# First loads in smaller parts over both queues, x laid out chunk by chunk, and GpSimd's low halves of the first weights in another order

## The chip, the cores and the metric

The kernel runs on 1 core of one Trainium2 chip. The metric is the device time of one execution in microseconds. TensorE multiplies matrices into PSUM; VectorE (DVE), ScalarE (ACT) and GpSimd (POOL) work elementwise; SyncE (SP) and the queue of ScalarE issue the DMAs that bring inputs from device memory into SBUF.

## The reference

One transformer block in float32, with x of 1 x 1024 x 256: linear attention with 16 query heads and 4 key/value heads of 128, then a ternary gated feed-forward block. Cut to what matters:

```python
q, k, v = x @ Wq.T, x @ Wk.T, x @ Wv.T          # (1024, 2048), (1024, 512), (1024, 512)
q = q * cos + rotate_half(q) * sin               # the same for k
qf, kf = elu(q) + 1, elu(k) + 1
state_t = sum over s <= t of kf_s v_s^T;  z_t = sum over s <= t of kf_s
attn_t = (qf_t @ state_t) / (qf_t . z_t + 1e-6)
x1 = layernorm(x + attn @ Wo.T)
out = layernorm(x1 + (silu(x1 @ w1q.T) * (x1 @ w3q.T)) @ w2q.T)   # w1q, w3q, w2q: ternary of w1, w3, w2
```

## The kernel before

The 1024 positions are cut into 8 chunks of 128, two of which are a pair (4 pairs). Per pair the projection has 5 units: unit 0 is k, units 1 to 4 are the four groups of q heads. The weight pieces are called K, Q0, Q1, Q2, V, Q3 (each 512 KB: 2 halves of 128 rows, index k, by 512 columns) and 6 to 9 for the output projection. The attention runs in 32 slots of one chunk and one group each.

Precision is kept by splitting: a float32 operand is written as a high half (ScalarE copies it, rounded, into `w_hi` or `xc_hi`) and a low half (operand minus high half, into `w_lo` or `xc_lo`). A split product (line 451) takes three matmuls at the fast rate. The low halves of the weights come from GpSimd in `split_weight` (line 1522), in the order that its program lists; each adds one to the semaphore `g_w`, and the table `BY_POOL` (line 291) says which count stands for which piece, so that `wait_split` waits for the right number. SyncE waits in the same way before it loads pieces 7, 8 and 9 into the places where Q1, Q2 and Q3 lay unsplit.

Nothing is split yet when the kernel starts. So units 0 and 1 of the first pair and the first two chunks of v use the unsplit operands, in slower matmuls (`project_raw`, line 427, 32 matmuls of 128 columns, each recorded as two passes; `project_v_raw`, line 463). The order on TensorE is: 7 matmuls on a tile of ones (line 758, the warm-up), `project_raw(0)` (K), `project_raw(1)` (Q0), `project_v_raw` twice, then unit 2 in split form, which needs both halves of Q1, then slot 0 with unit 3 (Q2), and so on. `project_raw(0)` goes chunk by chunk (c), half by half (k), head by head (h).

What it reads is loaded first: the first pair of x, transposed, in one DMA of 256 KB (`load_xt(0)`, SP), the two row halves of K in one DMA of 256 KB each (`load_first_k`: half 0 on ScalarE's queue, half 1 on SP's), then the cos/sin tables on ScalarE's queue and the 512 KB pieces on SP's. Each queue issues its DMAs in the order of its program.

ScalarE splits x and K, Q0, Q1, and later swaps halves of a unit for the rotation (`first_q_swap`, `swap_halves`); VectorE and GpSimd multiply by the tables (GpSimd: `first_q_times_sin`, `times_sin`), VectorE adds (`rotated`), ScalarE takes exp, VectorE makes the feature (`feature`).

Of the kernel before, what the change touches and what calls it, by code (L numbers as in the profile page):

```python
# [7 lines left out]
P = 128  # L8
F32 = mybir.dt.float32
# [40 lines left out]
def build(nc, x_seq, x_t, wk_t, w_in, wo_t, w1_t, w3_t, w13_t, w2_t, w2_rest, masks, tables, out):  # L50
    with ExitStack() as ctx:
# [137 lines left out]
        s_x = sem("x_loaded")  # L189
        s_k = [sem(f"first_weight_half_loaded{i}") for i in range(KT)]  # L190
        s_w = [sem(f"weight_slot_loaded{i}") for i in range(7)]
# [114 lines left out]
        def loaded(eng, i):  # L306
            if i == K:
                for k in range(KT):
                    eng.wait_ge(s_k[k], 16)
                return  # L310
            eng.wait_ge(s_w[SLOT[i]], 32 if i in (7, 8, 9) else 16)
# [41 lines left out]
        def _(sp):  # L353
# [11 lines left out]

            load_xt(0)
            load_first_k(sp, 1)
            for i in (Q0, Q1, V, Q2):
                load_piece(i)
# [46 lines left out]
        def _(pe):  # L416
            def project_raw(u):
                pe.wait_ge(s_xt[0], 16)
                if u:
                    loaded(pe, Q0)  # L420
                for c in range(2):
                    for k in range(KT):
                        if u == 0 and c == 0:
                            pe.wait_ge(s_k[k], 16)
                        for h in range(REP):

                            last = nc.tensor.matmul(chunk_ps(u, c)[:, h, :],  # L427
                                                    raw_piece(PIECE_OF_UNIT[u])[:, k, h * P:(h + 1) * P],
                                                    xt[0][:, k, chunk_of(c)], start=(k == 0 and h == 0),
                                                    stop=k == KT - 1, skip_group_check=True)  # L430
                    last.then_inc(p_u if c else p_u0[u], 1)

            def project(u, a):
                pair, r = divmod(u, UNITS)
                if a == 0:
                    pe.wait_ge(a_x, pair + 1)
                    pe.wait_ge(v_x, pair + 1)
# [18 lines left out]
            def project_v_raw(chunk):  # L456
                pair, c = divmod(chunk, 2)
                loaded(pe, V)
                if chunk == 2:
                    pe.wait_ge(a_v, 1)  # L460
                    pe.wait_ge(s_xt[1], 16)
                for k in range(KT):
                    last = nc.tensor.matmul(v_ps(chunk), xt[pair][:, k, c * P:(c + 1) * P], raw_piece(V)[:, k, :],  # L463
                                            start=(k == 0), stop=(k == KT - 1))
                last.then_inc(p_v, 1)

            def project_v(chunk):
                pair, c = divmod(chunk, 2)
                if c:
                    pe.wait_ge(a_kn, 2 * pair + 2)  # L470
                    if chunk == 3:
                        wait_split(pe, V)
                else:
                    pe.wait_ge(a_x, pair + 1)
                    pe.wait_ge(v_x, pair + 1)
                    pe.wait_ge(a_v, chunk)
# [315 lines left out]
        def _(act):  # L792
            def copy(out_ap, in_ap):
                return nc.scalar.activation(out_ap, in_ap, ACT.Copy)  # L794

            def split_x(pair):
                act.wait_ge(s_xt[pair % 2], 16 * (pair // 2 + 1))
                if pair >= 2:
                    act.wait_ge(p_u, unit(pair - 2, 4) + 1)
                    act.wait_ge(p_v, 2 * pair - 2)  # L800
                copy(xc_hi[pair % 2][:, :, :], xt[pair % 2][:, :, :]).then_inc(a_x, 1)
# [196 lines left out]


            load_first_k(act, 0)  # L1000
            load_tables(act, 0)
            split_x(0)
            split_weight(K)
# [45 lines left out]
        @block.vector  # L1049
        def _(dve):  # L1050
            def split_x(pair):
                dve.wait_ge(a_x, pair + 1)
                nc.vector.tensor_tensor(xc_lo[pair % 2][:, :, :], xt[pair % 2][:, :, :],
# [406 lines left out]
            nc.vector.memset(wsum[:, :], 0.0).then_inc(v_set, 1)  # L1460
            split_x(0)
            first_k_times_sin(0)
# [55 lines left out]
        def _(pool):  # L1518
# [157 lines left out]
```

## Time and profile before

| what | value |
|---|---|
| median of 3 runs | 268.38 us (267.84 to 268.69) |
| the profiled execution's own time | 268.31 us |
| its span, first to last instruction | 266.5 us |
| busy: PE, DVE, ACT, POOL | 97%, 79%, 55%, 50% |
| chain that ended last, share on PE | 93% |
| device memory read, written | 10.73 MB, 1.05 MB |

The span leaves 1.8 us of the execution's time outside. A row of the time line gives the start and the length of a group of instructions; in brackets stands how long the engine sat idle before the first of them, and what ended it. A matmul's recorded length is that of its way through the array; how fast matmuls follow each other is read from the count and the starts.

### The profile page before, as it was taken

The page shows a single profiled execution, that of the slowest core. Times are in us where ns is not written, and L with a number is a line of the kernel's source. Part 1 is how long each engine was busy: PE and PEld are TensorE (multiplying, and loading weights), DVE is VectorE, ACT ScalarE, POOL GpSimd, SP SyncE. Part 2 cuts the span into 40 slices and gives each one's busy share as a digit, 9 for nine tenths or more (in the row PEclk, how much of TensorE's full clock was granted, in tenths as well). Part 3 has the DMA queues.
Part 4 walks back from the last instruction along what each step waited for, and adds up shares of the span by engine and source line. Part 5 has one row for each costly group of instructions (what it writes and reads, how often), then busy time and mean ns, then how long its engine had stood idle before and what let it go on. Part 6 is the DMA issues. An engine that isn't in the chain of part 4 may idle for free.

```text
span 266.5 us, 5237 instructions
## 1 busy us (share of the span) xinstructions
PE 258.9 (97%) x1996; PEld 244.4 (92%) x1996; DVE 210.4 (79%) x390; ACT 146.7 (55%) x216; POOL 131.9 (50%) x89
## 2 busy tenths in 40 slices
PE   8999999989999999999999999999999999999992
PEld 7968888979999999999999999999999999999881
DVE  2876969998865979978949699899978859557565
ACT  4695777547454846392833554736264474434751
POOL 0896676704583264448525455194655416213452
PEclk9999999999999999999999999999999999999996
DMA  7944000503900010000000000000000000100102
GB/s 263 405 141 157 0 2 1 160 0 102 333 17 2 0 42 1 2 0 2 0 0 2 1 2 0 5 0 0 2 0 2 0 2 0 41 2 0 43 0 79
DMA packets 5796, 12.10 MB, mean 45 GB/s; under 512 B 546, under 2 KB 2572, under 8 KB 5772
## 3 DMA queue, kind: packets, MB, share of 16 engines
q1 hardware_dynamic: 5340, 11.12, 12.0%
q10 hardware_dynamic: 432, 0.66, 0.7%
q8 instruction: 16, 0.26, 0.4%
q14 instruction: 8, 0.07, 0.1%
HBM read 10.73 MB, written 1.05 MB: 44 GB/s over the span
## 4 chain that ended last, share of the span: by engine, by line
PE 93%; DVE 2%; ACT 2%; issue 1%; POOL 1%; POOLq 0%; ACTq 0%; DVEq 0%
PE ps L451 19%; PE ps L599 16%; PE ps L551 10%; PE ps L553 9%; PE ps L641 6%; PE ps L532 6%; PE ps L572 5%; PE ps L427 3%; PE ps L667 3%; PE ps L481 3%; PE ps L557 2%; PE ps L515 2%; PE ps L463 2%; PE ps L502 1%; PE ps L581 1%
## 5 line engine op out<-in xcount | busy, mean ns | idle before, releaser
L1540 POOL TENSOR_TENSOR by_sin<-by_sin,cos_sin 128x1024 f32<-128x1024 f32 x18 | 43.9, 2439 | 48.9 <-ACT by_sin L794 48.9
L794 ACT ACTIVATE by_sin<-ps 64x1024 f32<-64x1024 f32 (+1 forms) x40 | 39.1, 978 | 30.5 <-PE ps L451 29.6
L1545 POOL TENSOR_TENSOR q_lo<-qf,q_hi 128x512 fp32r<-128x512 f32 x24 | 36.2, 1510 | 30.0 <-ACT q_hi L794 30.0
L553 PE MATMUL ps<-state,qf 128*128 128x129 f32 x224 | 43.3, 275 | 0.0
L451 PE MATMUL ps<-xc_lo,w_hi 128*128 128x256 f32 x144 | 42.9, 298 | 0.0
L451 PE MATMUL ps<-xc_hi,w_lo 128*128 128x256 f32 x144 | 40.6, 282 | 0.0
L451 PE MATMUL ps<-xc_hi,w_hi 128*128 128x256 f32 x144 | 40.6, 282 | 0.0
L1069 DVE TENSOR_TENSOR by_cos<-ps,cos_sin 128x1024 f32<-128x1024 f32 x18 | 22.0, 1222 | 17.9 <-ACT by_sin L794 17.7
L553 PEld LDWEIGHTS ps<-state,qf 128*128 128x128 f32 x224 | 34.0, 192 | 0.0
L599 PE MATMUL ps<-wo_hi,at_lo 128*128 128x256 f32 x116 | 32.9, 284 | 1.0 <-DVE at_lo L1162 1.0
L599 PE MATMUL ps<-wo_lo,at_hi 128*128 128x256 f32 x116 | 32.7, 282 | 0.0
L599 PE MATMUL ps<-wo_hi,at_hi 128*128 128x256 f32 x116 | 32.6, 281 | 0.0
L1573 POOL TENSOR_TENSOR w_hi<-by_cos,w_hi 128x256 fp32r<-128x256 f32 x20 | 14.7, 743 | 34.1 <-ACT w_hi L794 34.1
L451 PEld LDWEIGHTS ps<-xc_lo,w_hi 128*128 128x128 f32 x144 | 27.3, 189 | 3.1 <-issue 2.1
L451 PEld LDWEIGHTS ps<-xc_hi,w_hi 128*128 128x128 f32 x144 | 27.3, 190 | 1.9 <-issue 1.1
L1076 DVE SCALAR_TENSOR_TENSOR by_cos<-by_cos,by_sin 128x1024 f32<-128x1024 f32 x18 | 27.0, 1502 | 1.8 <-POOL by_sin L1540 1.8
L844 ACT ACTIVATE qf<-by_cos,neg_one 128x1024 f32<-128x1024 f32 x15 | 17.3, 1152 | 19.5 <-PE ps L557 13.7
L451 PEld LDWEIGHTS ps<-xc_hi,w_lo 128*128 128x128 f32 x144 | 27.3, 190 | 0.0
L1162 DVE TENSOR_TENSOR at_lo<-ps,at_hi 128x512 fp32r<-128x512 f32 x29 | 19.8, 684 | 7.2 <-ACT at_hi L794 7.2
L794 ACT ACTIVATE at_hi<-ps 128x512 fp32r<-128x512 f32 x29 | 17.2, 592 | 14.9 <-PE ps L572 14.7
L551 PE MATMUL ps<-raw,probs 128*128 128x129 f32 x128 | 24.8, 275 | 0.0
L599 PEld LDWEIGHTS ps<-wo_hi,at_lo 128*128 128x128 f32 x116 | 21.8, 188 | 1.3 <-DVE at_lo L1162 1.2
(159 smaller groups left out, 669.4 us busy)
## 6 DMA issues: line engine op xcount, KB each, us to landing
raw_ffn<-wo_t SPq DMA_DIRECT2D x4, 512.0 KB, 3.3
raw_ffn<-w_t SPq DMA_DIRECT2D x3, 640.0 KB, 4.6
raw_ffn<-w_in SPq DMA_DIRECT2D x3, 512.0 KB, 7.7
xt<-x_t SPq DMA_DIRECT2D x4, 256.0 KB, 6.5
raw<-w_in SPq DMA_DIRECT2D x2, 512.0 KB, 6.1
x_all<-x_seq SPq DMA_DIRECT2D x2, 512.0 KB, 6.4
out<-x_all SPq DMA_DIRECT2D x7, 128.0 KB, 1.7
cos_sin<-tables SPq DMA_DIRECT2D x3, 256.0 KB, 4.5
```

The costliest lines, as they stand in the source:

```text
L451: last = nc.tensor.matmul(dst[:, h, :], wp[:, k, h * P:(h + 1) * P], xp[:, k, :], start=(k == 0 and m == 0), stop=(k == KT - 1 and m == 2))
L532: last = nc.tensor.matmul(score_ps, kp, qp, start=(m == 0), stop=(m == 2))
L551: last = nc.tensor.matmul(o, probs[:, h * P:(h + 1) * P], values, start=True, stop=chunk == 0)
L553: last = nc.tensor.matmul(o, qf[(GROUPS * pair + g) % 2][:, h, c * P:(c + 1) * P], state[:, g, 0:VW], start=False, stop=True)
L599: last = nc.tensor.matmul(y_ps[:, c, :], ap[:, h * P:(h + 1) * P], wp[:, hh, :], start=(hh == 0 and m == 0 and c == 0), stop=(hh == HEADS ...
L794: return nc.scalar.activation(out_ap, in_ap, ACT.Copy)
L844: nc.scalar.activation(dst, by_cos[u % 2][:, :, :], ACT.Exp, bias=neg_one[:, :]).then_inc(a_ex, 1)
L1069: nc.vector.tensor_tensor(by_cos[u % 2][:, :, :], unit_ps(u), table(pair, 0), ALU.mult).then_inc(v_cos, 1)
L1076: nc.vector.scalar_tensor_tensor(by_cos[u % 2][:, :, :].rearrange(flat), by_cos[u % 2][:, :, :].rearrange(flat), 1.0, by_sin[u % 2][:, :, ...
L1162: nc.vector.tensor_tensor(lo, at_ps, hi.bitcast(F32), ALU.subtract).then_inc(v_al, 1)
L1540: nc.gpsimd.tensor_tensor(by_sin[u % 2][:, :, :], by_sin[u % 2][:, :, :], sin, ALU.mult).then_inc(g_sin, 1)
L1545: nc.gpsimd.tensor_tensor(q_lo[n % 2][:, :, :], qf[(GROUPS * pair + g) % 2][:, :, c * P:(c + 1) * P], q_hi[n % 2][:, :, :].bitcast(F32), A ...
```

## The change

It touches three things.

1. The first loads. The first pair of x comes in two DMAs of 128 KB, one per chunk (`load_first_x`), each with a semaphore of its own, and its layout in memory and in SBUF is chunk by chunk (`xt_first`, a view of the same tile `xt[0]`). K comes in three parts: the two column halves of row half 0 (128 KB each) and row half 1 (256 KB). SP issues x chunk 0, part 1, x chunk 1; ScalarE's queue issues part 0, part 2, then the tables. TensorE waits for each part just before the matmul that reads it.
2. The split of x for the first pair is done in two instructions per engine instead of one; the counts `a_x` and `v_x` are one higher from then on.
3. GpSimd makes the low half of Q1 before that of Q0, both `first_q_times_sin` before that of Q0, and that of Q3 after `times_sin(2)` and after VectorE's third `rotated`.

```diff
+        xt_first = xt[0][:, :, :].rearrange("p k t -> p (k t)").rearrange("p (c k t) -> p c k t", c=2, k=KT)
...
-        BY_POOL = [K, Q0, Q1, Q2, Q3, 7, 8, 9]
+        BY_POOL = [K, Q1, Q0, Q2, Q3, 7, 8, 9]
...
-        def load_first_k(eng, k):
-            eng.dma_start(raw_piece(K)[:, k, :], rows(wk_t, k)).then_inc(s_k[k], 16)
+        def load_first_k(eng, part):
+            k, cols = [(0, slice(0, GW // 2)), (0, slice(GW // 2, GW)), (1, slice(0, GW))][part]
+            eng.dma_start(raw_piece(K)[:, k, cols], rows(wk_t, k)[:, cols]).then_inc(s_k[part], 16)
+
+        def load_first_x(eng, c):
+            eng.dma_start(xt_first[:, c, :, :], rows(x_t, 0)[:, c * DM:(c + 1) * DM].rearrange("p (k t) -> p k t", k=KT)
+                          ).then_inc(s_xt[0] if c else s_x0, 16)
...
             def project_raw(u):
-                pe.wait_ge(s_xt[0], 16)
                 if u:
                     loaded(pe, Q0)
                 for c in range(2):
+                    if u == 0:
+                        pe.wait_ge(s_xt[0] if c else s_x0, 16)
                     for k in range(KT):
-                        if u == 0 and c == 0:
-                            pe.wait_ge(s_k[k], 16)
                         for h in range(REP):
+                            if u == 0 and c == 0 and (k == 0 and h % 2 == 0 or k and h == 0):
+                                pe.wait_ge(s_k[2 * k + h // 2], 16)
...
+            def split_first_x(c):
+                act.wait_ge(s_xt[0] if c else s_x0, 16)
+                copy(xc_hi[0][:, :, chunk_of(c)], xt_first[:, c, :, :]).then_inc(a_x, 1)
...
             split_weight(K)
+            split_weight(Q1)
+            first_q_times_sin(0)
+            first_q_times_sin(1)
             split_weight(Q0)
-            first_q_times_sin(0)
-            split_weight(Q1)
-            first_q_times_sin(1)
             split_weight(Q2)
+            times_sin(2)
+
+            pool.wait_ge(v_ro, 3)
             split_weight(Q3)
-            times_sin(2)
```

What is issued first on the two queues, before: SP's first rows, in which `xt0` is the transposed x of the first pair, `raw` holds K, Q0 and V unsplit, and `raw_ffn` the other pieces.

```order
L360 DMA xt0<-x_t 128x512
L346 DMA raw<-wk_t 128x512
L357 DMA raw<-w_in 128x1024
L357 DMA raw_ffn<-w_in 128x1024
L370 DMA const<-masks 128x256
```

The same queue in the changed kernel. One DMA more stands ahead of Q0, and the bytes ahead of it are the same.

```order
L354 DMA xt0<-x_t 128x256
L351 DMA raw<-wk_t 128x256
L354 DMA xt0<-x_t 128x256
L366 DMA raw<-w_in 128x1024
L366 DMA raw_ffn<-w_in 128x1024
```

ScalarE at its start, before: its two DMAs, the table load, the split of x and those of K and Q0.

```order
L346 DMA raw<-wk_t 128x512
L349 DMA cos_sin0<-tables 128x512
L794 ACT_TABLE_LOAD
L794 ACTIVATE xc_hi0<-xt0 128x512 [waits xt_loaded0]
L794 ACTIVATE w_hi<-raw 128x1024 [waits first_weight_half_loaded1,first_weight_half_loaded0]
L794 ACTIVATE w_hi<-raw 128x1024 [waits weight_slot_loaded1]
```

And in the changed kernel. The tables are issued third, and the split of K stands behind that of x chunk 1.

```order
L351 DMA raw<-wk_t 128x256
L351 DMA raw<-wk_t 128x512
L358 DMA cos_sin0<-tables 128x512
L806 ACT_TABLE_LOAD
L806 ACTIVATE xc_hi0<-xt0 128x2x128 [waits first_x_chunk_loaded]
L806 ACTIVATE xc_hi0<-xt0 128x2x128 [waits xt_loaded0]
L806 ACTIVATE w_hi<-raw 128x1024 [waits first_weight_part_loaded2,first_weight_part_loaded1,first_weight_part_loaded0]
L806 ACTIVATE w_hi<-raw 128x1024 [waits weight_slot_loaded1]
```

GpSimd from its first low half on, before: `w_lo<-raw` x2 is K and Q0, `w_lo<-raw_ffn` Q1, Q2, Q3.

```order
L1522 TENSOR_TENSOR w_lo<-raw,w_hi 128x1024 [waits weight_high_split] x2
L1532 TENSOR_TENSOR by_sin1<-by_sin1,cos_sin0 128x4x128 [waits cos_sin_loaded0,first_q_chunk_swapped]
L1522 TENSOR_TENSOR w_lo<-raw_ffn,w_hi 128x1024 [waits weight_high_split]
L1532 TENSOR_TENSOR by_sin1<-by_sin1,cos_sin0 128x4x128 [waits unit_halves_swapped]
L1522 TENSOR_TENSOR w_lo<-raw_ffn,w_hi 128x1024 [waits weight_high_split] x2
L1540 TENSOR_TENSOR by_sin0<-by_sin0,cos_sin0 128x1024 [waits cos_sin_loaded0,unit_halves_swapped]
```

And in the changed kernel. Q1 has moved ahead of the first sine product, Q0 behind the second, and Q3 behind the whole of unit 2's, with a wait for VectorE.

```order
L1546 TENSOR_TENSOR w_lo<-raw,w_hi 128x1024 [waits weight_high_split]
L1546 TENSOR_TENSOR w_lo<-raw_ffn,w_hi 128x1024 [waits weight_high_split]
L1556 TENSOR_TENSOR by_sin1<-by_sin1,cos_sin0 128x4x128 [waits cos_sin_loaded0,first_q_chunk_swapped]
L1556 TENSOR_TENSOR by_sin1<-by_sin1,cos_sin0 128x4x128 [waits unit_halves_swapped]
L1546 TENSOR_TENSOR w_lo<-raw,w_hi 128x1024 [waits weight_high_split]
L1546 TENSOR_TENSOR w_lo<-raw_ffn,w_hi 128x1024 [waits weight_high_split]
L1564 TENSOR_TENSOR by_sin0<-by_sin0,cos_sin0 128x1024 [waits cos_sin_loaded0,unit_halves_swapped]
L1546 TENSOR_TENSOR w_lo<-raw_ffn,w_hi 128x1024 [waits weight_high_split,unit_rotated]
```

## Rows read from the trace of the kernel before

**Rows 1.** The page: shares of the span, and the granted clock in 40 slices.

```profile
PE 258.9 (97%) x1996; PEld 244.4 (92%) x1996; DVE 210.4 (79%) x390; ACT 146.7 (55%) x216; POOL 131.9 (50%) x89
...
PEclk9999999999999999999999999999999999999996
```

**Rows 2.** The chain in order of time, 0 to 60 us: start, length, what.

```profile
1.05 3.36 PE ps L758 x14
...
4.45 8.27 PE ps L427 x64
...
29.85 0.86 PE ps L515 x2
...
48.52 1.03 ACT by_sin L794
```

**Rows 3.** Time line of 0 to 30 us, the first users of the loads.

```profile
4.42 8.11 PEld L427 LDWEIGHTS ps<-xt,raw 128*128 128x128 f32 x64 [0.31 <-DMA xt<-x_t]
...
5.57 1.06 ACT L794 ACTIVATE w_hi<-raw 128x1024 fp32r<-128x1024 f32 x1 [0.78 <-DMA raw<-wk_t]
...
6.71 4.68 POOL L1522 TENSOR_TENSOR w_lo<-raw,w_hi 128x1024 fp32r<-128x1024 f32 x2 [6.26 <-ACT w_hi L794]
...
7.39 1.39 DVE L1100 TENSOR_TENSOR by_sin<-ps,cos_sin 64x512 f32<-64x512 f32 x2 [1.88 <-PE ps L427]
```

**Rows 4.** Passes by line: count, ns min/median/max, first and last start.

```profile
L758 PE MATMUL ps<-ones x14: 421/421/579, 1.1 to 4.0; 128*128 128x128 f32 x14
...
L427 PE MATMUL ps<-xt,raw x7: 421/421/552, 4.5 to 5.9; 128*128 128x128 f32 x7
...
L427 PE MATMUL ps<-xt,raw x16: 275/275/288, 6.3 to 8.0; 128*128 128x128 f32 x16
```

**Rows 5.** The first DMA issues: count, KB, us from issue to landing.

```profile
xt<-x_t SPq DMA_DIRECT2D x1, 256.0 KB, 3.4
raw<-wk_t ACTq DMA_DIRECT2D x1, 256.0 KB, 3.6
cos_sin<-tables ACTq DMA_DIRECT2D x1, 256.0 KB, 4.5
raw<-wk_t SPq DMA_DIRECT2D x1, 256.0 KB, 4.3
```

**Rows 6.** DMA queues from 2.38 to 2.9 us, then 10.15 to 10.4 (masks, 1 KB packets).

```profile
q1 hardware_dynamic: 45, 0.09, 46.5%
q10 hardware_dynamic: 31, 0.06, 41.2%
...
q1 hardware_dynamic: 95, 0.10, 110.7%
```

**Rows 7.** Time line of 0 to 30 us, low halves and their users.

```profile
12.75 1.20 ACT L794 ACTIVATE by_sin<-ps 64x512 f32<-64x512 f32 x2 [0.56 <-PE ps L427]
...
13.50 2.36 POOL L1522 TENSOR_TENSOR w_lo<-raw_ffn,w_hi 128x1024 fp32r<-128x1024 f32 x1
...
15.82 1.30 POOL L1532 TENSOR_TENSOR by_sin<-by_sin,cos_sin 128x512 f32<-128x512 f32 x1
...
15.98 0.19 PEld L451 LDWEIGHTS ps<-xc_lo,w_hi 128*128 128x128 f32 x1 [0.66 <-issue]
...
17.07 4.76 POOL L1522 TENSOR_TENSOR w_lo<-raw_ffn,w_hi 128x1024 fp32r<-128x1024 f32 x2
...
20.58 0.19 PEld L451 LDWEIGHTS ps<-xc_lo,w_hi 128*128 128x128 f32 x1
...
24.29 1.23 DVE L1076 SCALAR_TENSOR_TENSOR by_cos<-by_cos,by_sin 128x1024 f32<-128x1024 f32 x1 [1.83 <-POOL by_sin L1540]
...
27.11 1.22 DVE L1087 SCALAR_TENSOR_TENSOR qf<-qf,by_cos 128x1024 f32<-128x1024 f32 x1
```

**Rows 8.** Time line from 40 us on: the same two kinds of instruction.

```profile
40.81 1.75 DVE L1087 SCALAR_TENSOR_TENSOR qf<-qf,by_cos 128x1024 f32<-128x1024 f32 x1
...
45.93 3.36 POOL L1522 TENSOR_TENSOR wo_lo<-raw_ffn,wo_hi 128x1024 fp32r<-128x1024 f32 x1
```

More of the change, by code:

```diff
@@ L189, in build @@
         s_x = sem("x_loaded")
-        s_k = [sem(f"first_weight_half_loaded{i}") for i in range(KT)]
+        s_x0 = sem("first_x_chunk_loaded")
+        s_k = [sem(f"first_weight_part_loaded{i}") for i in range(3)]
         s_w = [sem(f"weight_slot_loaded{i}") for i in range(7)]
@@ L307, in loaded @@
             if i == K:
-                for k in range(KT):
-                    eng.wait_ge(s_k[k], 16)
+                for part in range(3):
+                    eng.wait_ge(s_k[part], 16)
                 return
@@ L421, in project_raw @@
                 for c in range(2):
+                    if u == 0:
+                        pe.wait_ge(s_xt[0] if c else s_x0, 16)
                     for k in range(KT):
-                        if u == 0 and c == 0:
-                            pe.wait_ge(s_k[k], 16)
                         for h in range(REP):
+                            if u == 0 and c == 0 and (k == 0 and h % 2 == 0 or k and h == 0):
+                                pe.wait_ge(s_k[2 * k + h // 2], 16)
                             last = nc.tensor.matmul(chunk_ps(u, c)[:, h, :],
                                                     raw_piece(PIECE_OF_UNIT[u])[:, k, h * P:(h + 1) * P],
-                                                    xt[0][:, k, chunk_of(c)], start=(k == 0 and h == 0),
+                                                    xt_first[:, c, k, :], start=(k == 0 and h == 0),
                                                     stop=k == KT - 1, skip_group_check=True)
@@ L435, in project @@
                 if a == 0:
-                    pe.wait_ge(a_x, pair + 1)
-                    pe.wait_ge(v_x, pair + 1)
+                    pe.wait_ge(a_x, pair + 2)
+                    pe.wait_ge(v_x, pair + 2)
                     if u == 3:
@@ L462, in project_v_raw @@
                 for k in range(KT):
-                    last = nc.tensor.matmul(v_ps(chunk), xt[pair][:, k, c * P:(c + 1) * P], raw_piece(V)[:, k, :],
+                    x = xt[pair][:, k, chunk_of(c)] if pair else xt_first[:, c, k, :]
+                    last = nc.tensor.matmul(v_ps(chunk), x, raw_piece(V)[:, k, :],
                                             start=(k == 0), stop=(k == KT - 1))
@@ L473, in project_v @@
                 else:
-                    pe.wait_ge(a_x, pair + 1)
-                    pe.wait_ge(v_x, pair + 1)
+                    pe.wait_ge(a_x, pair + 2)
+                    pe.wait_ge(v_x, pair + 2)
                     pe.wait_ge(a_v, chunk)
@@ L1000, in _ @@
             load_first_k(act, 0)
+            load_first_k(act, 2)
             load_tables(act, 0)
-            split_x(0)
+            split_first_x(0)
+            split_first_x(1)
             split_weight(K)
@@ L1050, in _, with split_first_x @@
         def _(dve):
+            def split_first_x(c):
+                dve.wait_ge(a_x, c + 1)
+                nc.vector.tensor_tensor(xc_lo[0][:, :, chunk_of(c)], xt_first[:, c, :, :],
+                                        xc_hi[0][:, :, chunk_of(c)].bitcast(F32), ALU.subtract).then_inc(v_x, 1)
             def split_x(pair):
-                dve.wait_ge(a_x, pair + 1)
+                dve.wait_ge(a_x, pair + 2)
                 nc.vector.tensor_tensor(xc_lo[pair % 2][:, :, :], xt[pair % 2][:, :, :],
@@ L1460, in _ @@
             nc.vector.memset(wsum[:, :], 0.0).then_inc(v_set, 1)
-            split_x(0)
+            split_first_x(0)
+            split_first_x(1)
             first_k_times_sin(0)
@@ L1660 @@
         "x_seq": lay(side(x)),
-        "x_t": lay(np.concatenate([side(x.T[:, i * PT:(i + 1) * PT]) for i in range(PAIRS)])),
+        "x_t": lay(np.concatenate([np.concatenate([side(x.T[:, i * P:(i + 1) * P]) for i in range(2)], 1)]
+                                  + [side(x.T[:, i * PT:(i + 1) * PT]) for i in range(1, PAIRS)])),
         "wk_t": lay(wk), "w_in": lay(np.concatenate([side(a) for a in (q[0], q[1], q[2], wv, q[3])])),
```

3 lines of the change are left out of this document (2 added, 1 removed).

## The prediction

> **What bounds the kernel now.** I read the page's shares first: TensorE (PE) is busy in 97% of the span, no other engine above 79% [rows 1]. Then the chain of waits in order of time: from 1.05 us on it is PE work almost without a break, and the first place where it leaves PE after the start is at 48.5 us, where ScalarE begins on what PE has just finished [rows 2]. So two things count: when PE begins its real work, and whether a new wait puts a hole into it. A shift at the start goes through, since the first stall (48.5 us) is itself timed by PE.
>
> The start is in the time line. The warm-up's 14 passes start from 1.1 to 4.0 us, and the first load of weights for line 427 at 4.42, after 0.31 us of idle time ended by a DMA [rows 3, 4]. The landings agree: x at 0.74 + 3.4 = 4.1 us, the first half of K at 0.75 + 3.6 = 4.35 [rows 5] (0.74 and 0.75 are when the two queues issue first). The warm-up's passes start 13 steps in 2.8 us, so 0.21 us apart, and the next one could have started at about 4.0. PE thus loses about **0.4 us** to the loads.
>
> What these 0.4 us are worth is a second question. From 4.5 to 5.9 us line 427's passes take 421 ns and start 0.21 us apart, like the warm-up's; from 6.3 us on they take 275 ns and start (8.0 - 6.3) / 15 = 0.11 us apart [rows 4]. The granted-clock row shows the top tenth throughout [rows 1], but these lengths and steps are those of the lower level (1.2 GHz) up to about 6.3 us and of the higher (2.4 GHz) after. The rise came 5.2 us after PE's first matmul. Work moved into the slow stretch counts half.
>
> **The change, part by part.**
>
> *x chunk 0 and K part 0.* 256 KB must land where 512 KB had to. Both queues deliver side by side: from 2.38 to 2.9 us 45 packets of SP's queue and 31 of ScalarE's [rows 6]. The masks' 1 KB packets show that small packets keep the engines full: 95 in 0.25 us, 0.10 MB, so about 400 GB/s [rows 6]. 256 KB fewer ahead are then 256 KB / 400 GB/s = 0.65 us: K part 0 lands at 4.35 - 0.65 = 3.7 us. The other end is that only half of it is saved, 4.0 us. From landing to PE's first pass went 4.42 - 4.35 = 0.1 us, so PE starts between 4.0 (the warm-up's end binds) and 4.1. I take 4.0: **0.4 us earlier**, 0.3 at the other end.
>
> *Its worth.* If the clock rises at 6.3 us again, PE has 2.3 us at the low level ahead of it instead of 1.9, and is ahead by 0.4 / 0.21 = 2 passes, worth 2 x 0.11 = **0.2 us**. If the rise came at or before PE's start, all 0.4 us would count.
>
> *The parts behind.* By bytes, K part 1 has to land with 128 KB more on its own queue and as much on the other: about 3.7 + 0.65 = 4.35 us; PE wants it after four slow passes, 4.0 + 0.85 = 4.85. Half 1 of K: about 4.8 (5.5 before, 1.18 + 4.3); wanted after eight, at 5.7. x chunk 1 is the third issue on its queue: 5.2 to 5.6 us; PE wants it after 16 passes, at 6.8. Cover of 0.5, 0.9 and 1.2 us; no stall. The tables go from second to third on ScalarE's queue: 5.7 us before (1.18 + 4.5), now between 5.7 and 6.4, since at most 256 KB more come ahead; VectorE wants them at 7.39 - 0.2 = 7.2 [rows 3, 5].
>
> *The splits on ScalarE.* The split of K started at 5.57 us; it now stands behind the second split of x, which starts at 5.2 to 5.6 and takes half of an instruction of about 0.6 us. So it starts at 5.6 to 6.0 and GpSimd's low half of K at 6.7 to 7.1, against 6.71 [rows 3]. It ends at 9.1 to 9.5 (4.68 / 2 = 2.34 each). The splits of K, Q0 and Q1 on ScalarE take 1.06 us each; from 6.0 on that is 9.2 us, so Q1's high half is there when GpSimd is done with K. Cost nothing; two additional instructions per engine lie in idle time.
>
> *Q1's low half earlier.* Before, it ended at 13.50 + 2.36 = 15.86 us, and PE's weight load for unit 2 came at 15.98 after 0.66 us of idle time [rows 7]. With PE 0.2 us earlier this would have been on the edge. Now it runs 9.5 to 11.8, ahead of the first sine product, which started at 12.27 before and can start at 12.0. The weight load is pulled ahead of the matmuls again: a gain of **0.05 us**, between 0 (the matmuls of line 463 were back to back) and 0.1.
>
> *Q0, Q2.* The second sine product starts when ScalarE's swap ends, 12.75 + 1.20 - 0.2 = 13.8 us (ScalarE had waited for PE there), and takes 1.30 [rows 7]. Then Q0's low half, 15.1 to 17.5, and Q2's, to 19.8 (2 x 2.36). Unit 3 wants Q2 at 20.58 - 0.25 = 20.3 [rows 7]; it was ready at 19.45 before. Cover shrinks from 1.1 to **0.5 us**: the tightest new place. Q0's is wanted only by the next pair's units.
>
> *Q3.* It moves from 19.4 to 21.8 us to behind VectorE's third `rotated`. In exchange the sine product of unit 2 no longer waits for it, and VectorE, idle 1.83 us there, is done about 0.6 us sooner, at 24.9 [rows 7]. Q3's low half then runs to 27.3, beside VectorE's `feature` at 27.11. Beside GpSimd that instruction took 1.75 us instead of 1.22 [rows 7, 8], so at most 0.5 us, and its result is wanted at 29.85 (the scores of slot 2), 1.5 us after its end [rows 2, 7]. PE wants Q3's low half after those scores too. Piece 9's load, which waits for it on SP, goes out at 27.4 instead of 21.9; behind it stands only a load that waits for the scores of slot 4, and ScalarE wants piece 9 in slot 3. Worth 0 to PE.
>
> **Sum.** 0.2 + 0.05 = 0.25 us. Against the profiled execution's own time, 268.31 (span 266.5), that gives 268.06; the median of the runs, 268.38, stands 0.07 above it and gives 268.13. I forecast **268.1 us**. The three runs differ by 0.85 us.
>
> **The rivals.**
>
> *The clock gives more.* If the rise comes before PE's start in some executions, or sooner because the 0.4 us hole is gone, the nine slow passes cost 9 x 0.10 = 0.9 us less, and the 0.4 us count in full: 268.4 - 1.3 = 267.1; with the first alone 268.0 - 0.1 = 267.9. For it: the runs' own spread, which the loads hardly make. Against: the rise came at 6.3 us in this trace although PE had worked since 1.05. The Trainium skill (TensorE: Matmul & The Clock Gate, Part 1) says that the number of matmuls before the rise differs from run to run of one kernel. One execution here cannot show it.
>
> *The parts come too late.* Were ScalarE's queue served only after SP's x chunk 0 and K part 1, K part 0 would land 128 KB / 400 GB/s = 0.3 us later, at 4.0 to 4.1, PE would start at 4.2, and only 0.1 + 0.05 us would be left: 268.2. The alternation from 2.38 us on, 45 to 31, speaks against it [rows 6]. The Trainium skill (DMA: Bandwidth & Descriptors, Queues, rings and completion order) has each engine take 9 to 17 descriptors from one queue before it turns to the other, which would be this case; with 8 packets per engine and part the trace does not agree. The end of this case is no change, 268.4.
>
> *GpSimd is late with Q2.* A low half takes 2.36 us where VectorE is light, but 3.36 in the row at 45.93 [rows 8]. From 15.1 us on two of them have to end by 20.3: it decides at 2.6 us each. With 3.36 each the second ends at 21.8, PE stalls 1.5 us ahead of unit 3, and with the 0.25 gained the time is 268.4 + 1.25 = 269.6. Against: in this very stretch, with VectorE as busy, all five took 2.34 to 2.38 [rows 3, 7].
>
> **How the numbers follow.** Forecast (0.1 to 0.4 us gained) 0.62; parts too late or nothing gained 0.16; more from the clock 0.15, of which half is beyond 0.8 us; Q2 late 0.07. The range holds the forecast, the no-change case with the runs' noise and most of the clock case: 267.3 to 268.8. A measurement can tell about 0.3% or 0.8 us from no change. The clock case in part (0.08) and noise (0.08) give faster 0.16; slower 0.07 (Q2 late); the same 0.77.
>
> **What would show it.** Right: line 427 begins at 4.0 to 4.1 us with no DMA named before it, the low level ends near 6.3, line 451 starts at about 15.75, Q1's low half ends before 12.5, Q2's before 20.3, and the first stall stays near 48.3. Wrong: idle time on PE ended by `raw<-wk_t` or `xt<-x_t`, a stall before unit 3 ended by `w_lo`, or a rise of the clock well before or after 6.3 us.

## The result, and the profile after

The changed kernel takes 268.93 us (268.73 to 269.38, 7 runs) against 268.12 us (267.59 to 268.69, 7 runs) for the kernel before on the same chip: a ratio of 1.0038, with a 95% interval of 1.0025 to 1.0051. It is slower by 0.8 us, outside the predicted range of 267.3 to 268.8. The profiled execution took 269.37 us with a span of 267.5; before these were 268.31 and 266.5. Medians below count every execution, and ratios leave out the slow ones: one of 432.7 us in tables_from_sp, and three of the kernel before in that session.

The start went as forecast. The weight loads and passes of the changed kernel's line 438 (427 before), with start, length, operation, and in brackets the idle time and what ended it:

```profile
3.99 2.28 PEld L438 LDWEIGHTS ps<-xt,raw 128*128 128x128 f32 x16
7.38 5.63 PEld L438 LDWEIGHTS ps<-xt,raw 128*128 128x128 f32 x48 [1.10 <-DMA xt<-x_t]
```

PE loads its first weights at 3.99 us instead of 4.42 [rows 3], with no wait named. Sixteen passes later it stands still until 7.38, for x chunk 1. That chunk was to land at 5.2 to 5.6 us. The first DMA issues (count, size of each, median us from issue to landing), which answer to [rows 5]:

```profile
xt<-x_t SPq DMA_DIRECT2D x2, 128.0 KB, 4.2
raw<-wk_t ACTq DMA_DIRECT2D x1, 256.0 KB, 3.6
cos_sin<-tables ACTq DMA_DIRECT2D x1, 256.0 KB, 7.3
raw<-wk_t ACTq DMA_DIRECT2D x1, 128.0 KB, 2.8
raw<-wk_t SPq DMA_DIRECT2D x1, 128.0 KB, 3.2
```

The three parts of K came as computed or sooner: part 0 at 0.74 + 2.8 = 3.5 us, part 1 at 1.17 + 3.2 = 4.4, half 1 at 1.18 + 3.6 = 4.8. The tables needed 7.3 us from issue to landing where they had needed 4.5. The chain in order of time shows what that did. Its columns are start, length, what:

```profile
1.66 7.34 DMA cos_sin<-tables
9.10 0.69 DVE by_sin L1123
9.81 0.70 DVE by_sin L1123
...
19.80 0.69 ACT ps L844
20.51 0.70 DVE qf L1155
21.34 0.63 PE ps L514 x4
21.97 2.87 PE ps L462 x24
```

Before, the chain up to here was PE work alone. Now it is the tables until 9.00 us, then VectorE's first sine product at 9.10 (7.39 before [rows 3]), the rotation and the exp of the first units, and the feature for which PE waits before the last part of slot 0. Unit 3 follows at 21.97. The same rows of the chain before:

```profile
16.15 2.96 PE ps L451 x24
19.11 0.86 PE ps L515 x2
19.98 0.87 PE ps L502 x8
20.85 2.87 PE ps L451 x24
```

So unit 3 is 1.12 us later, and the span 1.0 us longer. Behind unit 3 nothing differs: the first stall after the start, ScalarE's row after what PE has finished, is at 49.65 instead of 48.52 [rows 2], and it has the same parts.

The 1.12 us divide on PE's own time line. The first matmuls of slot 0 start at 19.34 us (18.95 before), so the hole before x chunk 1 had left 0.39 us behind. The other 0.73 come between the two halves of slot 0, where PE waits for VectorE:

```profile
19.34 1.02 PE L527 MATMUL ps<-qf,x_all 128*128 128x512 f32 x2
20.20 0.60 PE L514 MATMUL ps<-const,x_all 128*128 128x128 f32 x4
21.34 0.63 PE L514 MATMUL ps<-const,x_all 128*128 128x128 f32 x4 [0.55 <-DVE qf L1155]
```

Why x chunk 1 and the tables were late is in the windows. Columns: window, PEclk, busy share and count of PE, PEld, DVE, ACT, POOL, PEclk of the window, busy share of the DMA engines, GB/s. First the kernel before, then the changed one:

```profile
3.00:4.00 1.00, 1.00 (x7) 1.00 (x6) 0.00 (x0) 0.00 (x0) 0.00 (x0) 1.00 1.07 412
4.00:5.00 1.00, 0.96 (x4) 0.69 (x4) 0.18 (x1) 0.63 (x1) 0.00 (x0) 1.00 1.07 412
5.00:6.00 1.00, 1.00 (x7) 1.00 (x6) 0.51 (x1) 0.43 (x1) 0.00 (x0) 1.00 1.06 430
```

```profile
3.00:4.00 1.00, 1.00 (x7) 1.00 (x7) 0.11 (x1) 0.84 (x2) 0.00 (x0) 1.00 0.97 342
4.00:5.00 1.00, 1.00 (x7) 1.00 (x7) 0.31 (x1) 0.00 (x0) 0.00 (x0) 1.00 0.51 159
5.00:6.00 1.00, 1.00 (x12) 1.00 (x11) 0.00 (x0) 0.00 (x0) 0.00 (x0) 1.00 0.77 223
6.00:7.00 1.00, 0.47 (x5) 0.27 (x3) 0.00 (x0) 0.00 (x0) 0.00 (x0) 1.00 0.92 360
```

Before, the DMA engines are full and move over 400 GB/s. In the changed kernel they fall to half busy and 159 GB/s from 4 to 5 us, with three DMAs of 512 KB already issued. The queues have work and the engines don't get it: a **dry stretch**. From 4 to 6 us they moved (412 + 430) - (159 + 223) = 460 KB less, a little more than x chunk 1 and the tables together (384 KB). That is one part of the lateness and not all of it, as the run x_whole shows below: there the tables are as late without such a stretch.

### The profile page after: what moved, and what is told of

Same layout as the page of the kernel before. It is cut to its first block, busy times and chain, and to the rows that moved or that the text cites. A ratio compares the mean times of both kernels' runs of the same rounds, so it can differ in the third digit from the quotient of the medians.

```text
span 267.5 us, 5241 instructions
## 1 busy us (share of the span) xinstructions
PE 258.6 (97%) x1996; PEld 244.0 (91%) x1996; DVE 210.9 (79%) x391; ACT 146.9 (55%) x217; POOL 131.8 (49%) x89
## 3 DMA queue, kind: packets, MB, share of 16 engines
HBM read 10.73 MB, written 1.05 MB: 44 GB/s over the span
## 4 chain that ended last, share of the span: by engine, by line
PE 85%; DVE 4%; ACT 3%; DMA 3%; issue 2%; POOL 1%; ACTq 0%; POOLq 0%; DVEq 0%
PE ps L462 18%; PE ps L611 16%; PE ps L563 10%; PE ps L565 9%; PE ps L653 6%; PE ps L544 6%; PE ps L584 5%; DMA cos_sin<-tables 3%; PE ps L679 3%; PE ps L493 3%; PE ps L569 2%; PE ps L527 2%; PE ps L593 1%; PE ps L514 1%; ACT w_hi L806 1%
## 5 line engine op out<-in xcount | busy, mean ns | idle before, releaser
L860 ACT ACTIVATE qf<-by_cos,neg_one 128x1024 f32<-128x1024 f32 x15 | 17.3, 1152 | 19.0 <-PE ps L569 13.8
```

Source lines behind the costliest of these rows:

```text
L860: nc.scalar.activation(dst, by_cos[u % 2][:, :, :], ACT.Exp, bias=neg_one[:, :]).then_inc(a_ex, 1)
```

## The experiments

The ratio is to the kernel before on the same chip in the same session, where that took 268.12 us for after, 267.86 for the next four kernels, 268.07 for the four behind them, 267.73 for the three from tables_late on, and 267.84 for the last two. The last two columns are the starts, in each profiled execution, of VectorE's first sine product and of unit 3's matmuls in the chain.

| kernel | median us (runs) | ratio, 95% interval | span | sine product | unit 3 |
|---|---|---|---|---|---|
| before | 268.12 (7) | | 266.5 | 7.39 | 20.85 |
| after | 268.93 (7) | 1.0038 (1.0025 to 1.0051) | 267.5 | 9.10 | 21.97 |
| pool_order_only | 267.91 (12) | 1.0002 (0.9990 to 1.0014) | 266.0 | 7.09 | 20.44 |
| loads_only | 269.24 (8) | 1.0047 (1.0029 to 1.0066) | 267.6 | 8.26 | 22.03 |
| k_halves | 268.06 (12) | 1.0004 (0.9993 to 1.0016) | 266.4 | 7.45 | 20.82 |
| x_whole | 268.85 (12) | 1.0039 (1.0020 to 1.0058) | 268.0 | 9.52 | 22.39 |
| tables_second | 270.40 (6) | 1.0105 (1.0060 to 1.0149) | 271.5 | 11.01 | 25.85 |
| two_on_act | 268.07 (12) | 1.0005 (0.9993 to 1.0017) | 266.2 | 7.68 | 20.55 |
| tables_from_sp | 268.16 (12) | 1.0007 (0.9996 to 1.0018) | 266.5 | 7.31 | 20.70 |
| masks_third_on_act | 268.23 (10) | 1.0008 (0.9998 to 1.0019) | 266.8 | 7.72 | 21.17 |
| tables_late | 269.96 (6) | 1.0092 (1.0066 to 1.0119) | 268.2 | 9.12 | 22.57 |
| hold_q0 | 268.32 (12) | 1.0019 (1.0009 to 1.0030) | 266.4 | 7.37 | 20.73 |
| parts_by_rows | 268.84 (12) | 1.0044 (1.0020 to 1.0067) | 268.2 | 8.85 | 22.57 |
| tables_late_new_order | 269.41 (6) | 1.0058 (1.0039 to 1.0077) | 267.6 | 9.11 | 21.98 |
| two_on_act_held | 268.12 (12) | 1.0010 (0.9997 to 1.0023) | 266.0 | 6.96 | 20.32 |

Spans and starts are those of one execution per kernel, and three of these stand well above their kernel's median: x_whole (269.80), parts_by_rows (269.96) and tables_second (273.28).

In every row the span less unit 3's start is 245.5 to 245.8 us. So all that these kernels differ by is decided before unit 3. In most it is decided by what of two things comes last: PE's own work, or VectorE's path. That path has a fixed length: in after, x_whole and tables_late_new_order, where the chain runs through it, unit 3 starts 12.87 us after the sine product in all three. With 7.39 + 12.87 = 20.26 and unit 3 at 20.85, the kernel before has **0.6 us of slack** on it. With GpSimd's order of before there is a third thing, the low half of Q1 that unit 2 needs; it comes last in loads_only and tables_late.

### Which half of the change

*pool_order_only*: the loads of before, GpSimd's order of the change.

```diff
-            split_weight(Q0)
-            first_q_times_sin(0)
             split_weight(Q1)
+            first_q_times_sin(0)
             first_q_times_sin(1)
+            split_weight(Q0)
             split_weight(Q2)
-            split_weight(Q3)
             times_sin(2)
+
+            pool.wait_ge(v_ro, 3)
+            split_weight(Q3)
```

> The kernel before with GpSimd's new order alone, the loads as before. Theory A (the loads are what costs: in the changed kernel the second x chunk and the tables landed late): the time is that of the kernel before within 0.3 us, the first DMA landings stay at 4.1 to 5.7 us, line 451 begins at 16.0 us. Theory B (the new order costs): about 1 us slower than before, 269.1, with idle time on PE before unit 3.

*loads_only*: the changed kernel with GpSimd's order of before (the same lines the other way round).

> The changed kernel with GpSimd's old order: the new loads alone. Theory A: as slow as the changed kernel or slower by up to 0.5 us (the low half of Q1 then ends late, behind that of Q0 and the first sine product), 268.9 to 269.4; x chunk 1 lands at 7 us or later again. Theory B: back at the time of before, 268.1.

The new order alone changes nothing (1.0002), the loads alone cost all of it (1.0047). In loads_only PE waited for Q1's low half before unit 2. The reason lies in x chunk 1 and not in the tables, which came at 7.9 us: ScalarE splits K only behind x chunk 1 (at 7.36), so GpSimd begins at 8.80 instead of 6.71 [rows 3], and from there it works without a pause through K, Q0, the first sine product and Q1:

```profile
8.80 4.70 POOL L1546 TENSOR_TENSOR w_lo<-raw,w_hi 128x1024 fp32r<-128x1024 f32 x2 [8.36 <-ACT w_hi L806]
...
14.69 2.36 POOL L1546 TENSOR_TENSOR w_lo<-raw_ffn,w_hi 128x1024 fp32r<-128x1024 f32 x1
```

```profile
17.19 0.36 PE L462 MATMUL ps<-xc_lo,w_hi 128*128 128x256 f32 x1 [0.75 <-POOL w_lo L1546]
```

The changed kernel has no such wait. The new order is a cover that the kernel needs only once the loads are late.

### Which of the parts

*k_halves*: K in its two row halves again, x still in two chunks; half 0 and the tables on ScalarE's queue, half 1 between the two x chunks on SP's. The waits for the parts are changed to match.

```diff
-            k, cols = [(0, slice(0, GW // 2)), (0, slice(GW // 2, GW)), (1, slice(0, GW))][part]
+            k, cols = [(0, slice(0, GW)), (1, slice(0, GW))][part]
...
             load_first_k(act, 0)
-            load_first_k(act, 2)
             load_tables(act, 0)
```

> The changed kernel with K in two row halves of 256 KB as before (half 0 on ScalarE's queue, half 1 on SP's between the two x chunks), so five DMAs ahead of Q0 instead of six, and the tables second on ScalarE's queue. Theory A1 (the engines run out of prepared rows: about 560 packets by 4 us, then only 110 per us, so each DMA more of short rows ahead costs about 1 us at the slowest engine): the dry stretch after 4 us is shorter, x chunk 1 lands at about 6.3 us, PE's hole before the second chunk is about 0.3 us instead of 1.3, the time 268.1 to 268.5. Theory A2 (it is only the third place on its queue that makes the tables and x chunk 1 late): tables back at 5.7 us, x chunk 1 still late at 7.3.

*x_whole*: the first x in one DMA of 256 KB, K and the tables as in the change.

```diff
-            load_first_x(sp, 0)
+            sp.dma_start(xt_first, rows(x_t, 0).rearrange("p (c k t) -> p c k t", c=2, k=KT)).then_inc(s_xt[0], 16)
             load_first_k(sp, 1)
-            load_first_x(sp, 1)
```

> The changed kernel with x of the first pair in one DMA of 256 KB again (rows of 2 KB), K still in three parts and the tables third on ScalarE's queue: five DMAs ahead of Q0. Theory A1: shorter dry stretch as in the run with K in halves; PE begins at 4.3 us or so, no hole at the second chunk, tables at about 7.5 us, time 268.0 to 268.4. Theory A2: tables still at 9.0 us since they stay third, and the rotation of the first chunk waits for them as in the changed kernel: 268.9.

Both have five DMAs ahead of Q0. With two on ScalarE's queue (k_halves) x chunk 1 lands at 5.85 us, the tables at 5.5, and the time is that of before. With three (x_whole) PE gets x whole and never stands in a hole, but the tables take 7.8 us from issue to landing, as in the changed kernel, and the ratio is the changed kernel's:

```profile
1.66 7.76 DMA cos_sin<-tables
9.42 0.03 issue
...
9.52 0.69 DVE by_sin L1122
```

So the late tables are enough to cost 0.4%, with no hole on PE.

Nor does it take a dry stretch to make them late. In x_whole the engines moved less than before from 4 to 6 us, but they stayed 89% and 101% busy (columns as above):

```profile
4.00:5.00 1.00, 1.00 (x6) 1.00 (x6) 0.75 (x2) 0.52 (x2) 0.00 (x0) 1.00 0.89 330
5.00:6.00 1.00, 1.00 (x7) 1.00 (x7) 0.01 (x1) 0.97 (x1) 0.00 (x0) 1.00 1.01 344
```

What they moved was mostly something else. From 5 to 8 us, by the queues' counts, SP's queue moved 0.84 MB and ScalarE's 0.23 MB. Q0, 512 KB issued by SP at 1.65 us, landed at 8.4, a microsecond ahead of the tables (9.42), 256 KB issued at 1.66.

### The third place on ScalarE's queue

*tables_second*: the tables change places with K's half 1 on that queue.

```diff
             load_first_k(act, 0)
+            load_tables(act, 0)
             load_first_k(act, 2)
-            load_tables(act, 0)
```

> The changed kernel with the tables second and K's row half 1 third on ScalarE's queue; SP as in the changed kernel. Theory C (what stands third on ScalarE's queue is served late, because both queues run out of prepared rows after their second DMA): the tables are back at 5.5 to 6 us, K's row half 1 lands at 7 us or later and PE has idle time ended by raw<-wk_t, 268.5 to 269. Theory D (the tables are late because at their turn SP's queue is at Q0, whose packets are four times as long, and they share the engines turn by turn): K's row half 1 lands at about 5.5, x chunk 1 at 5.5 to 6, the time 268.0.

*two_on_act*: K's half 1 goes to SP's queue, ahead of x chunk 1. Six DMAs ahead of Q0, as in the change.

```diff
             load_first_k(sp, 1)
+            load_first_k(sp, 2)
             load_first_x(sp, 1)
...
             load_first_k(act, 0)
-            load_first_k(act, 2)
             load_tables(act, 0)
```

> The same first six DMAs, but four on SP (x chunk 0, K parts 1 and 2, x chunk 1) and two on ScalarE's queue (K part 0, tables). Theory A1 (the number of rows ahead is what runs dry): a dry stretch after 4 us as in the changed kernel, x chunk 1 at 7 us, 268.6 to 269. Theory C (three on ScalarE's queue): no dry stretch, tables at 5 us, x chunk 1 at 5.8 to 6.2, 267.8 to 268.1.

*tables_from_sp*: the tables go to SP's queue, behind x chunk 1.

```diff
             load_first_x(sp, 1)
+            load_tables(sp, 0)
...
             load_first_k(act, 2)
-            load_tables(act, 0)
```

> The changed kernel with the tables issued by SP, fourth, right behind x chunk 1 and ahead of Q0; ScalarE's queue has two DMAs (K parts 0 and 2). Theory C: no dry stretch; x chunk 1 lands at 5.5 and the tables at 6.2 us, PE has no hole, VectorE begins its sine product at 7.2 us, the time 267.8 to 268.1. Theory A1: x chunk 1 and tables at 7 to 8 us, 268.6.

*masks_third_on_act*: the kernel before, with the masks' DMA taken from SP's queue to the third place of ScalarE's.

```diff
-            sp.dma_start(const[:, :], masks[:, :]).then_inc(s_const, 16)
...
             load_first_k(act, 0)
             load_tables(act, 0)
+            act.dma_start(const[:, :], masks[:, :]).then_inc(s_const, 16)
```

> The kernel before with the masks (128 KB, wanted only at 19 us) moved from SP's queue to ScalarE's as a third DMA: the disputed placement by itself. Theory C: the masks land at 8 to 9 us although only 512 KB of the first loads stand ahead of them, with a spread of 2 us between the engines, and the engines' share falls below 0.9 at about 5 us. Theory D: they land at about 7 us, each of their packets taking turns with one of Q0, and the share stays at 1. Both: the time within 0.3 us of before.

In tables_second the lateness goes to what stands third. The tables land 3.6 us after their issue, and K's half 1, issued third, 7.2 us after:

```profile
cos_sin<-tables ACTq DMA_DIRECT2D x1, 256.0 KB, 3.6
raw<-wk_t ACTq DMA_DIRECT2D x1, 256.0 KB, 7.2
```

PE waits 2.79 us for it, and its passes then take 421 ns, those of the lower level (1.2 GHz), until 13.8 us: the rise of the clock, which came at 4.8 us in the changed kernel and at 6.3 before, had not come when the pause began at 6.1. This profiled execution is the slowest of the six. With only two DMAs on ScalarE's queue nothing comes that late, whichever two they are (tables at 4.8 us in two_on_act, at 7.2 in tables_from_sp), and the time is that of before, though six small DMAs stand ahead of Q0. masks_third_on_act divides the two effects: the engines stayed full, so the third place does not by itself make a dry stretch. Yet its 128 KB took 6.0 us from issue to landing (7.65 us), where the tables ahead of them, 256 KB, took 4.4. The third DMA is late here too; nobody waits for the masks so early, and the time is that of before.

### What competes

*tables_late*: the kernel before with the tables issued by SP behind Q1.

```diff
                 load_piece(i)
+                if i == Q1:
+                    load_tables(sp, 0)
...
             load_first_k(act, 0)
-            load_tables(act, 0)
```

> The kernel before with one edit: the cos/sin tables are issued by SP behind Q1 instead of by ScalarE's queue. The first loads of x and K are as before, so TensorE has no hole; only the tables come late, at an estimated 8.2 to 8.8 us by the bytes ahead of them (5.7 before). My theory (VectorE's first sine product is a second path with about 0.6 us of slack, through the rotation, the exp and the feature of unit 1 to slot 0 and unit 3) expects VectorE's sine product at about 8.7 instead of 7.39 us, unit 3's first matmul 0.6 to 0.9 us later than before, and 0.5 to 0.8 us more in all: 268.5 to 268.9 where the kernel before takes 268.0. The rival (what cost the changed kernel its time is TensorE's hole before x chunk 1) expects no change from late tables alone: within 0.2 us of before.

*hold_q0*: the changed kernel; SP waits for x chunk 0 before it issues Q0.

```diff
             load_first_x(sp, 1)
+            sp.wait_ge(s_x0, 16)
             for i in (Q0, Q1, V, Q2):
```

> The changed kernel, but SP issues Q0 and what follows only when x chunk 0 has landed (3.4 us). If the queue's later 512 KB loads compete with x chunk 1 and the tables while these are prepared or moved, x chunk 1 lands at 5.5 to 6 us, the tables at 6 to 7, and the time is 268.0 to 268.2, as before. If their lateness comes from the number of DMAs that stand ahead of them alone, they land at 7.3 and 9 us as in the changed kernel, and the time is 268.9.

*parts_by_rows*: row half 0 of K in two DMAs of 64 rows of 2 KB. Six DMAs, fewer packets.

```diff
-            k, cols = [(0, slice(0, GW // 2)), (0, slice(GW // 2, GW)), (1, slice(0, GW))][part]
+            k, lanes = [(0, slice(0, P // 2)), (0, slice(P // 2, P)), (1, slice(0, P))][part]
```

> The changed kernel, but row half 0 of K is cut into two DMAs of 64 rows of 2 KB instead of two of 128 rows of 1 KB. The DMAs are as many (six ahead of Q0), the packets of the two parts half as many. If the number of DMAs on the queues sets the lateness, the tables land at about 9 us and x chunk 1 at 7.3 as in the changed kernel, and the time is 268.9. If the number of packets or descriptors sets it, both come earlier by a part (tables at 7 to 8 us) and the time is 268.2 to 268.5. TensorE begins line 438 up to 0.3 us later, since it waits for both parts.

hold_q0 is the clearest run of the study. One wait, and the tables land 4.6 us after their issue (7.3), x chunk 1 at 6.08 us (7.33), K's half 1 at 4.98. ScalarE takes x chunk 1 at 6.10, and the dry stretch has gone from 4 to 6 us:

```profile
cos_sin<-tables ACTq DMA_DIRECT2D x1, 256.0 KB, 4.6
```

```profile
4.00:5.00 1.00, 1.00 (x6) 1.00 (x6) 0.31 (x1) 0.00 (x0) 0.00 (x0) 1.00 1.01 307
5.00:6.00 1.00, 1.00 (x7) 1.00 (x6) 0.00 (x0) 0.00 (x0) 0.00 (x0) 1.00 1.06 359
6.00:7.00 1.00, 1.00 (x8) 1.00 (x8) 0.43 (x1) 0.90 (x2) 0.00 (x0) 1.00 0.79 307
```

These are single executions, and with the same loads the tables landed 1.05 us apart in after and loads_only; the tables now come 2.7 us sooner. The 512 KB DMAs that SP issues from 2.1 us on are thus what kept x chunk 1 and the tables from the engines. The engines' less busy stretch is still there, at 6 to 8 us, where it hits Q0, for which nobody waits. The chain is PE work again, and the span 266.4. Yet the runs give a ratio of 1.0019, with 1 outside its interval: by the medians half of the loss is back, not all. The interval overlaps the changed kernel's (1.0009 to 1.0030 against 1.0025 to 1.0051), so the size of the gain is not well known, and the profile has nothing to show for the rest. The twelve runs lie between 268.02 and 268.63 and those of before between 267.32 and 268.45; the profiled execution of before in the table belongs to the upper end of that spread.

parts_by_rows met neither expectation. The tables came at 7.96 us, a microsecond sooner, x chunk 1 at 7.79, 0.5 later, and PE waited at the start for both parts. The tables' microsecond says nothing of packets, as loads_only, with the parts of the changed kernel, had them at 7.9 as well. What followed is a second case of the late clock:

```profile
5.06 9.47 PE L439 MATMUL ps<-xt,raw 128*128 128x128 f32 x64 [0.66 <-DMA raw<-wk_t]
```

```profile
L439 PE MATMUL ps<-xt,raw x20: 374/421/552, 5.1 to 9.2; 128*128 128x128 f32 x20
```

PE had worked from 1.05 to 4.4 us, stood for 0.66, and then took 421 ns a pass until 9.2 us, where 6.3 us was the end of these passes before [rows 4]. The twelve runs reach from 267.45 to 270.51, with a median of 268.84; the profiled one, at 269.96, is among the slower of them.

tables_late took 2.2 us more than before (269.96 against 267.73), where I had expected 0.5 to 0.8. GpSimd's order of before made the difference again, here through the late tables themselves: the first sine product waits for them, through VectorE and ScalarE, and Q1's low half stands behind it:

```profile
17.72 0.36 PE L453 MATMUL ps<-xc_lo,w_hi 128*128 128x256 f32 x1 [1.84 <-POOL w_lo L1523]
```

It could not tell which of the two consequences, the hole on PE or VectorE's late start, costs the changed kernel its time. The next run could.

### The cause by itself, and a try at both

*tables_late_new_order*: the edit of tables_late, on pool_order_only.

> The run tables_late (the loads of before, tables issued by SP behind Q1) with GpSimd's new order. In tables_late the tables came at 9.0 us, GpSimd's first sine product waited behind them, Q1's low half behind that, and TensorE stood still for 1.84 us before unit 2. Here Q1's low half stands ahead of the sine products, and TensorE has no hole before x chunk 1 either, so the late tables act through VectorE alone: sine product at about 9.1 us (7.39 before), less about 0.6 us of slack, gives unit 3 about 1.1 us later than before. My theory (VectorE's path to unit 3 is what the changed kernel's loads made late) expects a ratio of about 1.003 to 1.005 to the kernel before, 268.6 to 269.1 if that takes 267.9. The rival (TensorE's hole before x chunk 1 cost it) expects the time of before, a ratio below 1.001.

*two_on_act_held*: the edits of two_on_act and hold_q0 together.

> A try at the best of both: two DMAs on ScalarE's queue (K part 0, tables), four on SP's (x chunk 0, K part 1, K row half 1, x chunk 1), and Q0 issued only when x chunk 0 has landed. Landings expected: x chunk 0 at 3.3, K part 0 at 3.5, tables at 4.7, x chunk 1 at 5.7 to 6.2 us (6.75 without the wait). TensorE begins line 439 at 4.0 to 4.1 us with no hole, VectorE its sine product at 7.2 to 7.4. If the earlier start is worth what I computed, the time is 0.2 us below the kernel before (ratio 0.999); if nothing of it reaches the end, the ratio is 1.000 or, as in hold_q0, 1.002.

In tables_late_new_order everything but the tables comes as before; line 429 runs without a hole. The tables land at 9.01 us, and the chain is the changed kernel's, row for row:

```profile
2.59 6.42 DMA cos_sin<-tables
9.11 0.69 DVE by_sin L1101
...
20.52 0.70 DVE qf L1133
```

```profile
21.36 0.63 PE L504 MATMUL ps<-const,x_all 128*128 128x128 f32 x4 [0.72 <-DVE qf L1133]
```

Unit 3 starts at 21.98 us, in the changed kernel at 21.97. The ratio of 1.0058 has an interval that overlaps the changed kernel's. So the late tables alone, through VectorE, give the whole of the loss, and what PE's hole leaves behind (0.39 us at slot 0) lies inside it. The rival, that the hole is what sets the time, has fallen. No run has this hole with the tables in time; an estimate from the 0.39 us is that it would then cost about that much.

In two_on_act_held every load is there before it is wanted (tables 4.83 us, x chunk 1 5.82, K's half 1 5.49), line 440 starts at 4.2 us without a wait, and the span is the shortest of all, with that of pool_order_only. Its ratio is 1.0010 with 1 inside the interval. The earlier start of PE, computed at 0.2 us, is not to be seen in the times of any kernel. No kernel of the study beats the kernel before.

## Why the prediction was wrong, point by point

*What bounds the kernel* held: PE's chain, and a shift at the start goes through to the end, in all fifteen kernels of the table to within 0.3 us. What I left out is that a second path ran 0.6 us behind it, from the tables over VectorE to slot 0. I priced the tables against VectorE's start (7.2 us), and not what a later VectorE would cost. The sum that was missing: 9.10 - 7.39 = 1.71 us later, less 0.59 of slack, is 1.12, unit 3's delay.

*x chunk 0 and K part 0*: right, PE starts at 3.99. The landings were 0.2 us better than my better end.

*Its worth*, 0.2 us: not shown. In the changed kernel the passes take 275 ns from about 4.8 us on instead of 6.3 (the 391 ns below is the pass in which the change falls), so the clock case that I gave 0.15 had come true in that execution, and the hole ate it: slot 0 was 0.39 us late all the same. In other executions the step to 275 ns fell elsewhere: in hold_q0 eleven passes up to 6.3 us still take 421. With the slow passes lasting at least as long as before, unit 3 starts 0.12 us sooner there (20.73 against 20.85), a hint that something of the 0.2 is real, from one execution of each.

```profile
L438 PE MATMUL ps<-xt,raw x14: 275/275/391, 4.6 to 6.2; 128*128 128x128 f32 x14
```

*The parts behind*: **this is the step that failed**. K's parts were right to 0.1 us. But "x chunk 1 is the third issue on its queue: 5.2 to 5.6 us" measured 7.33, and the tables, "between 5.7 and 6.4, since at most 256 KB more come ahead", 9.00. I reckoned in bytes at 400 GB/s, from the sentence that small packets keep the engines full, and that sentence rested on the masks' 95 packets [rows 6], a single DMA in the middle of a long full stream. At the start, where each DMA had been issued a moment before, the rate was 342, 159 and 223 GB/s. The bytes ahead of a transfer tell about how early it can land (K part 0 even came 0.2 us before that), not how late, and I used them for both ends. "At most 256 KB more" left out what is issued behind: hold_q0 shows that it counts, and x_whole that it delays the tables even with the engines at work.

*"No stall"* fell with it: 1.1 us on PE for x chunk 1, and 0.7 us before the last part of slot 0.

*The splits on ScalarE*: about 1.9 us later than forecast, with x chunk 1 (K's split at 7.68, its low half on GpSimd at 8.80), and still at no cost, since Q1's low half, 11.76 to 14.12 us, was ready for unit 2 at 16.1. Only the new order did that.

*Q1's low half earlier*: its gain of 0.05 us is within nothing (pool_order_only 1.0002), but as a cover it is worth 0.75 us of stall, as loads_only shows. I had valued the move by the kernel before, whose loads the change was about to alter.

*Q0, Q2, Q3*: no cost, as forecast, but in the changed kernel partly by luck. Q2's low half ended at 18.90 + 2.39 = 21.29 us, 1.5 later than forecast and behind the 20.3 at which I had unit 3 want it; it kept its cover of about 0.5 us because unit 3 was late too. With the loads of before (pool_order_only) it ended at 19.7 and unit 3 came at 20.44, as computed. In tables_from_sp it ended at 20.55 and unit 3's first weight load came at 20.67: there the cover was used up, so my third rival was close. The moved Q3 fell beside `feature`, which took 1.92 us, 0.7 longer and not 0.5, at no cost to PE:

```profile
16.53 2.43 POOL L1546 TENSOR_TENSOR w_lo<-raw,w_hi 128x1024 fp32r<-128x1024 f32 x1
18.90 2.39 POOL L1546 TENSOR_TENSOR w_lo<-raw_ffn,w_hi 128x1024 fp32r<-128x1024 f32 x1
```

*The rivals*: "the parts come too late" had the right name and the wrong part. It let K part 0 be late and ended at no change. The alternation of the queues, which I cited against it, held: K part 0 on ScalarE's queue landed at 3.5 us, 0.9 ahead of part 1 on SP's, so it did not wait until SP's first two DMAs were served. None of my three rivals ended slower because of a load.

A rule of the Trainium skill (DMA: Bandwidth & Descriptors, Rules for kernel authors) advises to make one large transfer of many small ones, and says that spreading DMAs over the issuing engines brings no bandwidth. The traces agree with the first here, at 128 KB a part: from 3 to 6 us the engines moved less than before, by the windows above. The second is about bandwidth; when each load landed did depend on its place in the queues (the tables at 9.00 us in the changed kernel, at 4.8 in two_on_act).

**What stays open** is why the engines run dry. The number of DMAs is not it alone (two_on_act has as many and no loss), nor is the third place (masks_third_on_act). Whether the number of packets is, parts_by_rows does not settle. How deep the stretch is differs between executions too: loads_only has the loads of the changed kernel and was 69% busy from 4 to 5 us, at 223 GB/s. Open is also why the third DMA on ScalarE's queue gets so small a share of the engines beside SP's 512 KB loads. What the runs do show is that with these parts most of the loss needs both, three DMAs on ScalarE's queue with the tables or K's half 1 last, and the 512 KB loads issued right behind.

## What to carry to other kernels

Before splitting first loads, list the consumers of *every* load behind the split, with the slack of the path that each feeds; here the tables landed 1.7 us before VectorE could use them, its path had 0.6 us more, and they came 3.3 later. A landing computed from the bytes ahead is the early end: give it an upper end from a row in which as many DMAs are just as fresh, or hold back the large loads that nobody needs yet. A reordering that is worth nothing alone can be the cover that another edit needs, so price the halves of a change both alone and together.

## What the runs showed of the hardware

- With six small DMAs and the first 512 KB ones issued within 2.5 us over two queues, the DMA engines were 51% busy from 4 to 5 us, at 159 GB/s, against 107% and 412 GB/s before. Another execution of the same loads (loads_only) had 69% and 223 GB/s. One wait on the issuing queue brought 101% and 307 GB/s in the same microsecond.
- Behind a part of 128 KB on ScalarE's queue, a DMA of 256 KB took 3.6 to 4.3 us from issue to landing when it stood second. When it stood third, with 512 KB loads on SP's queue right behind, it took 6.0 to 7.8, and 4.6 when these were held back until 3.2 us. With busy engines too (x_whole): from 5 to 8 us SP's queue moved 0.84 MB, ScalarE's 0.23.
- In single executions, pauses of PE in the first microseconds were followed by a late rise of the clock where it had not risen yet: 0.66 us at 4.4 us by 421 ns passes until 9.2 us, and 2.79 us at 6.1 by such passes until 13.8. Executions without such a pause had 275 ns passes from 4.8 to 7 us on. A pause of 0.91 us at 6.5 us, after the rise, was followed by passes of 275 ns at once.
